# VectorE waits for its own result behind every second tile of a chunk in the last three layers

## The edit

`step(ins)` lets the instruction raise the semaphore `dve` and makes DVE's queue wait until it is raised, so that the next DVE instruction starts only once this one has finished. It now stands behind the tiles u = 1 and u = 3 of a chunk of six, in layers 1 to 3; the last tile of a call, which raises the semaphore that ScalarE waits for, is left as it was.

```diff
             def add_tiles(l, j, tiles):
                 c, at = gathered[l][j], rows_of(l, j)
                 for u in tiles:
                     ins = v.scalar_tensor_tensor(out=at[:, u, :], in0=we_bc[:, :], scalar=wT[:, c, u:u + 1],
                                                  in1=at[:, u, :], op0=ALU.mult, op1=ALU.add)
+
+                    if l in MIXED and u % 2 and u != tiles[-1]:
+                        step(ins)
                 return ins
```

## The program it belongs to

```python
def _gine_layer(x, src, dst, edge_attr, eps, We, be, W1, b1, gamma, beta, W2, b2):
    e = edge_attr @ We + be
    m = jax.nn.relu(x[src] + e)
    agg = jax.ops.segment_sum(m, dst, num_segments=x.shape[0])
    h = ((1.0 + eps) * x + agg) @ W1 + b1
    mu = jnp.mean(h, axis=0)
    var = jnp.mean(jnp.square(h - mu), axis=0)
    h = (h - mu) * jax.lax.rsqrt(var + BN_EPS) * gamma + beta
    h = jax.nn.relu(h)
    return jax.nn.relu(h @ W2 + b2)
...
for l in range(L):
    x = _gine_layer(x, src, dst, edge_attr, eps[l], We[l], be[l], W1[l], b1[l], gamma[l], beta[l], W2[l], b2[l])
```

## Where the time went without the edit

| | before |
|---|---|
| time, median of three runs | 1781.43 us |
| the profiled execution's own time | 1783.74 us |
| its span in the profile | 1782.0 us |
| TensorE matmuls busy | 1457.7 us (82%) |
| DVE busy | 1316.1 us (74%) |
| GpSimd (POOL) busy | 1096.0 us (62%) |
| ScalarE (ACT) busy | 934.0 us (52%) |
| granted TensorE clock, mean | 0.941 of full speed |

### Profiler output for the unedited kernel

One profiled execution on the slowest core, in us unless ns is written; L12 is line 12 of the kernel. 1 busy time (PEld: TensorE's weight loads), 2 busy tenths in 40 slices (PEclk: granted clock), 3 DMA queues, 4 the chain that ended last, 5 costly groups with the idle time before them and its releaser, 6 DMA issues.

```text
span 1782.0 us, 22039 instructions
## 1 busy us (share of the span) xinstructions
PE 1457.7 (82%) x6876; PEld 648.2 (36%) x6948; DVE 1316.1 (74%) x2538; ACT 934.0 (52%) x1060; POOL 1096.0 (62%) x1080
## 2 busy tenths in 40 slices
PE   2686988886877887888888888889878888898797
PEld 2232333332333333333443333334433333334464
DVE  6789888888547888777577788786578787775634
ACT  1454444444334666666436767675456676662321
POOL 4777777777215777777046777774267777770033
PEclk8897989997989999999999999999999999998889
DMA  6776677777237777777257877774477777866343
GB/s 221 200 201 196 182 201 196 201 221 225 76 103 212 214 213 213 210 200 212 80 159 226 228 226 211 213 237 124 134 217 226 223 221 208 240 198 230 147 147 113
DMA packets 119078, 343.23 MB, mean 193 GB/s; under 512 B 20696, under 2 KB 24876, under 8 KB 118702
## 3 DMA queue, kind: packets, MB, share of 16 engines
q0 software_dynamic: 85248, 278.41, 55.0%
q1 hardware_dynamic: 32302, 60.78, 10.5%
q10 hardware_dynamic: 1408, 2.56, 0.4%
HBM read 323.61 MB, written 19.96 MB: 193 GB/s over the span
## 4 chain that ended last, share of the span: by engine, by line
PE 47%; DVE 15%; POOL 12%; ACT 12%; issue 7%; DMA 5%; DVEq 1%; POOLq 0%; SPq 0%; ACTq 0%
PE ps L1787 43%; POOL ring L812 11%; ACT ring L1581 10%; DVE ring L998 8%; PE ps L1852 3%; DMA ring<-x_table,idxT 2%; DVE lg L1053 1%; POOL ring L863 1%; DVE aggT L1413 1%; DMA stage<-x_table,idxT 1%; DMA aggT<-pair_table,token_i 1%; DVE onehot L992 1%; DMA x_table<-ring 1%; DMA mix<-in_edge_weight 1%; ACT zT L1705 0%
## 5 line engine op out<-in xcount | busy, mean ns | idle before, releaser
L812 POOL DMA_INDIRECT ring<-x_table,idxT x1014 | 1039.7, 1025 | 514.5 <-issue 294.3
L998 DVE SCALAR_TENSOR_TENSOR ring<-we_bc,wT,ring 128x512 f32<-128x512 f32 x1014 | 688.4, 746 | 76.1 <-DMA ring<-x_table,idxT 71.5
L1581 ACT ACTIVATE ring<-ring 128x3072 f32<-128x3072 f32 x161 | 444.7, 2762 | 284.5 <-DVE ring L998 284.5
L1787 PE MATMUL ps<-ring,onehot 128*32 128x512 f32 x2028 | 352.7, 637 | 198.5 <-ACT ring L1581 194.5
L1627 ACT ACTIVATE zT<-ps 128x512 f32<-128x512 f32 x336 | 189.4, 600 | 141.8 <-PE ps L1787 126.1
L1787 PE MATMUL ps<-zT,xT 128*32 128x512 f32 (+2 forms) x752 | 254.9, 612 | 1.6 <-DVE mix L1188 1.6
L1787 PE MATMUL ps<-ring,zT 128*128 128x512 bf16 x1011 | 251.6, 383 | 5.1 <-issue 0.8
L1053 DVE TENSOR_REDUCE lg<-ps 128x128 f32<-128x512 f32 x208 | 142.9, 687 | 102.6 <-PE ps L1852 61.8
L1787 PEld LDWEIGHTS ps<-ring,onehot 128*32 128x32 f32 x2028 | 70.9, 111 | 378.2 <-ACT ring L1581 242.0
L1787 PE MATMUL ps<-w,zT 128*125 128x512 f32 (+2 forms) x320 | 146.7, 622 | 22.1 <-ACT zT L1705 22.1
L1787 PE MATMUL ps<-aggT,w 128*128 128x512 f32 (+1 forms) x384 | 143.4, 524 | 6.9 <-DVE aggT L1054 3.6
(11 more groups left out here) (310 smaller groups left out, 1298.4 us busy)
## 6 DMA issues: line engine op xcount, KB each, us to landing
ring<-x_table,idxT POOLq DMA_INDIRECT x1014, 3.8
zT<-slot_table SPq DMA_DIRECT2D x36, 312.5 KB
w<-in_L_gnn_W SPq DMA_DIRECT2D x8, 1024.0 KB, 10.6
ring<-in_L_ffn_W SPq DMA_DIRECT2D x16, 512.0 KB, 9.7
x_table<-ring SPq DMA_DIRECT2D x24, 250.0 KB
ring<-in_x SPq DMA_DIRECT2D x1, 2304.0 KB
x_table<-ring SPq DMA_DIRECT2D x9, 256.0 KB
stage<-in_x ACTq DMA_DIRECT2D x9, 256.0 KB
```

Source lines behind the costliest of these rows:

```text
L812: gp.indirect_dma_start(out=to, out_offset=None, in_=table[:, :], in_offset=bass.IndirectOffsetOnAxis(ap=idx, axis=0)).then_inc(done, 16)
L998: ins = v.scalar_tensor_tensor(out=at[:, u, :], in0=we_bc[:, :], scalar=wT[:, c, u:u + 1], in1=at[:, u, :], op0=ALU.mult, op1=ALU.add)
L1581: a.activation(at, at, ACT.Relu).then_inc(relu_done, 1)
L1787: return nc.tensor.matmul(o, lhsT, rhs, start=start, stop=stop)
```

## Measured

The edit cost 1.1% of the run time.

The kernel with the waits takes 1804.03 us (median of 10 runs, 1799.02 to 1814.23); the kernel before, run beside it, takes 1785.63 us (median of 10). The ratio is 1.0111, 95% interval 1.0084 to 1.0137, so about 20 us are lost. A second comparison, made with the last experiments, gave 1.0082 (1.0051 to 1.0112), about 15 us. The forecast was 1786.2 us in a range of 1781.5 to 1791.5; 4.2 us of the difference to 1804.03 is that the kernel before itself took 1785.63 us here and 1781.43 us in the three runs that the forecast started from.

The account below looks back on a forecast made before the run. No one engine was taken to bound the last three layers; matmuls held 48.9% of the chain. Charging only 22 chunks 0.24 us each gave 5.3 us, trimmed to 4.8: 1781.4 + 4.8 = 1786.2 us, range 1781.5 to 1791.5.

Parts of the forecast that it names:

- The direction: Whole kernel: slower, 1786.2 us from about 1781.4; chance 0.58 for slower by over 0.2%.
- the cost of one wait: DVE's tiles, last three layers: lost overlap plus 40 ns gap, about 0.12 us a wait, 26 us for 213.
- the share of DVE's delay that reaches the end: Last three layers: only waits on the chain count, 5.3 us of 26 us; elsewhere DVE's idle time absorbs them.
- 22 chunks: Terms of line 998 hold 7.6% of the 1160 us chain, 88 us or 22 chunks; at 0.24 us each, 5.3 us.
- the chunks that newly join the path and those that leave it: Last three layers' chain: chunks finding another path and near-miss chunks joining taken as even, a little off for full queues.
- the rival: GpSimd's gathers, 94 us on the chain: pauses between tiles shorten them 6%, giving 1777 us; faster by over 0.2%, chance 0.11.

Follow-up runs that it names:

- the last experiments: Against the kernel before: GpSimd 128x256 fill between third and fourth gather, ratio 1.0135; that fill plus DVE's small addition ahead of the tiles, ratio 1.0142.

## Looking back

### Why the prediction was wrong

**The direction and the cost of one wait held.** The forecast was slower, 1786.2 us; the kernel took 1804.03 us against 1785.63 us before, at a ratio of 1.0111, about 20 us lost. A second comparison of the same two kernels gave a ratio of 1.0082, about 15 us. Each of the 213 waits was to cost 0.12 us of DVE's time, in overlap lost and a gap gained. Six tiles went from 4.07 to 4.31 or 4.32 us, which is two waits of 0.12 us. The Trainium skill, page "VectorE: DVE Perf Modes", section "The DRAIN you can't avoid", tells of eight copies that took the same time with a semaphore behind each as with one behind the last. This case's trace does not agree for these additions: a tile without a wait ahead of it starts 0.665 us after the one before, and with one 0.785 us.

**The step that failed is the share of DVE's delay that reaches the end.** The forecast took from the chain of waits that the terms set the pace in 22 chunks, charged these alone, 5.3 us in all, and took the chunks that newly join the path and those that leave it as even. A delay of 22 us given to DVE alone, by one small addition ahead of each chunk's tiles, cost 12 us (ratio 1.0067, 1.0042 to 1.0092). The same waits in a kernel with one gather less a chunk, where GpSimd had about 100 us of waiting for free slots, cost 13.8 us by the medians (1764.21 to 1777.97 us) and 9.3 us by the ratios. So a third to a half of the delay comes through, and not a fifth. This is the main cause of the measured outcome: the waits lengthen DVE's stream of tiles by 26 us in the last three layers, and where DVE's delay is tested by itself it costs 9 to 14 us of the 15 to 20 us lost. Joining and leaving were not even: the terms hold 7.6% of the chain of waits before the change, and 11.8% and 13.4% in two executions after it, as well as 11.8% with the small addition. Even 13.4%, which is 36 chunks of 4.32 us, would give only 8.6 us, so the chain also hides paths that are nearly as long; that a chunk which is off it by less than the 0.24 us pays too is the likely reading, and no run shows it chunk by chunk.

**A term was missing, and had the wrong sign in the rival.** The sum had no cost for the gathers, and the forecast's strongest way to a faster kernel was that pauses between tiles would shorten them. They lengthened them. A gather beside the tiles ends 0.15 to 0.17 us after the end of a tile in 274 of 291 cases of the kernel before. Its commonest length is that of two tiles less the 0.30 us that lie between gathers: 1.02 us without waits, 1.15 us with a wait in each pair, 1.27 us with a wait behind each tile. GpSimd's 702 ring gathers of these layers took 721.4 us before and 742.4 us with the change. The Trainium skill, page "SBUF — State Buffer", section "SBUF: two separate sides", says that DVE and GpSimd share a pair of ports under an exclusive lock that is held for a whole instruction, by a DVE instruction with two inputs in SBUF against a GpSimd instruction that reads SBUF. The tie of the gathers' ends to the tiles' ends agrees with a lock of that kind; the runs do not show which access of the gather waits.

**What that term is worth stays open.** GpSimd's stream is near the path: a fill that gave it about 27 us, with DVE untouched, cost 24 us (ratio 1.0135). Yet with DVE's addition put to that fill the loss was 25 us, so the two delays overlap in what they cost. The change lengthens the gathers by 18 to 21 us. At the fill's rate that alone would be worth 16 to 19 us, as much as the whole loss; if instead DVE's part is taken first, 1 to 11 us are left for the gathers. The runs don't decide between these two divisions, because no kernel has the longer gathers without the longer stream of tiles. Either way the longer stream of tiles is the cause, through DVE's own results and through the gathers tied to it. Each of these losses is uncertain by 4 to 6 us. Since the small addition ahead of the tiles also came with 6 us of longer gathers, its 12 us may hold a little of them.

### What to carry to other kernels

Where three engines are nearly in balance, a product of delay and share in the chain of waits can come out far too small: here it gave 5 us, and a delay of DVE alone cost 12 us. The share itself is unsteady: the gathers held 20.3% and 6.7% of the chain in two executions of the same kernel. Delay the engine by itself before trusting such a product, and don't add up the costs of two such engines: 12 us and 24 us alone made 25 us together. Look at what runs beside the instructions that you stretch: here gathers on GpSimd grew by as much per pair of tiles as the pair did. And a wait between independent instructions of one engine isn't free; it costs the overlap and the gap, 0.12 us for tiles of 0.75 us.

### What the runs showed of the hardware

A gather issued beside DVE's stream of tiles with two inputs in SBUF doesn't end at just any time, but 0.15 to 0.17 us after a tile has ended (274 of 291), or under 0.05 us after it where every tile is waited for (259 of 290). With a wait in each pair both occur (230 and 52 of 299). Most such gathers advance in steps of two tiles: the commonest lengths are 1.02, 1.15 and 1.27 us, with 0.30 us between gathers, for pairs of 1.33, 1.45 and 1.57 us. With no tile beside it, a gather mostly takes 0.95 us. A GpSimd fill of 0.22 us between two gathers moved the next one by only 0.08 us, since most of it fell into the 0.30 us that lie between gathers in any case; one of 0.33 us moved it by 0.18 us.
